# Second step of a fused attention and kernel-making convolution: k shifted by matrix products, correlation placed ahead of the applies, strided convolution split

**Trace summary.** How to read it: one execution, slowest core, us unless ns; L and a number is a source line. 1 busy time by engine, 2 the same in 40 slices (tenths; PEclk the granted TensorE clock), 3 DMA queues, 4 the chain that set the end, 5 groups by cost and what they waited for, 6 DMA issues and landing times.

```text
span 449.5 us, 8529 instructions
## 1 busy us (share of the span) xinstructions
PE 424.1 (94%) x3414; PEld 184.7 (41%) x3414; DVE 290.1 (65%) x710; ACT 208.5 (46%) x423; POOL 25.1 (6%) x37
## 2 busy tenths in 40 slices
PE   5898389889999999999999999999999999999996
PEld 2243126353346225623553345423462356345431
DVE  5885788838775885678576868487668426811322
ACT  1054407637564654485447546555546544621100
POOL 1000000100010001000010001000100000000000
PEclk9999779899999999999999999999999999999999
DMA  8900950388329952798159824993218521744244
GB/s 218 255 6 15 233 124 4 93 178 197 83 84 209 226 127 82 155 207 200 43 136 215 210 49 118 224 221 83 84 48 190 137 72 28 173 98 129 55 111 116
DMA packets 53847, 58.85 MB, mean 131 GB/s; under 512 B 6304, under 2 KB 43376, under 8 KB 52784
## 3 DMA queue, kind: packets, MB, share of 16 engines
q1 hardware_dynamic: 53472, 57.91, 54.6%
q10 hardware_dynamic: 336, 0.40, 0.3%
HBM read 17.95 MB, written 16.78 MB: 77 GB/s over the span
## 4 chain that ended last, share of the span: by engine, by line
PE 88%; DVE 7%; ACT 2%; issue 1%; POOL 0%; ACTq 0%; DVEq 0%; POOLq 0%
PE conv_ps L465 38%; PE wide L540 13%; PE mats L562 7%; PE wide L595 7%; PE wide L517 4%; PE mats L579 3%; PE conv_ps L654 3%; PE wide L552 2%; PE mats L568 2%; PE conv_ps L480 2%; PE mats L487 1%; DVE raw L881 1%; DVE x L773 1%; PE mats L489 1%; PE cols L475 1%
## 5 line engine op out<-in xcount | busy, mean ns | idle before, releaser
L465 PE MATMUL conv_ps<-band,conv_w 128*64 128x512 f32 x768 | 181.1, 602 | 0.6 <-ACT conv_w L1065 0.6
L465 PEld LDWEIGHTS conv_ps<-band,conv_w 128*64 128x64 f32 x768 | 48.4, 135 | 89.1 <-issue 84.2
L773 DVE SCALAR_TENSOR_TENSOR x<-conv_ps,x 128x512 f32<-128x512 f32 x64 | 43.7, 683 | 57.5 <-PE conv_ps L465 57.3
L1124 ACT ACTIVATE raw<-raw,neg_max 128x512 f32<-128x512 f32 x64 | 45.5, 711 | 69.5 <-DVE neg_max L949 64.2
L1055 ACT ACTIVATE band<-x,neg_mr,rstd 64x2048 f32<-64x2048 f32 x28 | 58.6, 2096 | 1.6 <-PE conv_ps L465 1.1
L540 PE MATMUL wide<-band,weight_sb 128*64 128x210 f32 (+3 forms) x240 | 58.4, 645 | 0.0
L1140 ACT ACTIVATE x<-wide,mean_x 128x512 f32<-128x512 f32 x64 | 38.9, 688 | 26.7 <-PE wide L595 26.6
L913 DVE BATCH_NORM_STATS2 bn<-x 128x6 f32<-128x512 f32 x64 | 39.6, 680 | 5.3 <-ACT x L1140 4.8
L881 DVE TENSOR_SCALAR_CACHE_REDUCE raw<-wide 128x512 f32<-128x512 f32 x64 | 40.3, 686 | 4.1 <-PE wide L517 3.7
L800 DVE BATCH_NORM_STATS2 bn<-xin 128x6 f32<-128x512 f32 x64 | 39.2, 677 | 2.8 <-DMA xin<-x 2.7
L929 DVE STREAM_TRANSPOSE raw<-raw 128x1024 f32<-128x1024 f32 x32 | 39.5, 1236 | 0.1
(11 more groups left out here) (99 smaller groups left out, 339.9 us busy)
## 6 DMA issues: line engine op xcount, KB each, us to landing
out<-x SPq DMA_DIRECT2D x124, 128.0 KB, 2.4
xin<-x SPq DMA_DIRECT2D x28, 512.0 KB, 8.4
band<-band SPq DMA_DIRECT2D x31, 260.0 KB, 4.1
band<-band SPq DMA_DIRECT2D x30, 243.8 KB, 4.2
kT<-kT SPq DMA_DIRECT2D x16, 196.0 KB
kT<-kT_ends SPq DMA_DIRECT2D x16, 196.0 KB
xin<-x SPq DMA_DIRECT2D x8, 192.0 KB, 4.5
weight_sb<-weights SPq DMA_DIRECT2D x1, 816.5 KB, 7.9
```

The costliest lines, as they stand in the source:

```text
L465: mm = nc.tensor.matmul(conv_ps[64 * h:64 * h + 64, c % CONV_BANKS, :], conv_w[slot][:, h, kw, :], band[slot][h][:, PPC * c:PPC * (c + 1), ...
L773: V.scalar_tensor_tensor(y, conv_ps[:, c % CONV_BANKS, :].rearrange("p (g w) -> p g w", w=W), 0.0, y, ALU.max, ALU.add).then_inc(y_out, 1)
L1124: A.activation(logits[:, n, i], logits[:, n, i], ACT.Exp, bias=neg_max[:, i:i + 1], accum_out=part[:, i, n:n + 1]).then_inc(exp_done, 1)
```

**Starting point.**

| what | value |
|---|---|
| median of 3 runs | 451.17 us (450.66 to 451.49) |
| the profiled execution's own time | 451.36 us |
| its span | 449.5 us |
| TensorE busy | 424.1 us (94%) |
| VectorE busy | 290.1 us (65%) |
| ScalarE busy | 208.5 us (46%) |
| chain that ended last: TensorE, VectorE, ScalarE | 88%, 7%, 2% |
| x1 out of PSUM, ScalarE, 128 x 512 | 688 ns each, 64 times |
| x1 statistics, VectorE, 128 x 512 | 680 ns each, 64 times |
| band normalised, ScalarE, 64 x 2048 | 2096 ns each, 28 times |

**Task.**

```python
x = x + L0(_gn(x))      # 1x1 convolutions phi, g (softmax over all) and theta, attention of channels, mask
x = x + L1(_gn(x))

def L1(x, w_qk, weight, temperature):
    qk = conv(x, w_qk, stride 3)                       # 42 x 42
    q, k = split(qk); q, k = l2_normalised(q), l2_normalised(k)
    attn = 5 x 5 shifts: sum over h, w of shifted q times k        # the correlation
    ak = conv(attn, weight); ak = ak / norm(ak)
    kern = weight + ak * temperature                   # one 3 x 3 kernel for each image
    return relu(conv(x, kern of the image, padding 1))
```

**Change tried.** In the second step alone, four shifted copies of k are made on TensorE, as products with a shifted identity into the free banks of `wide`, and copied to SBUF by VectorE; the DMAs stay for the other steps. There TensorE correlates image 0 ahead of the four apply rounds of image 1, and weight product, norm and placing stand between and after these rounds. VectorE makes the kernel between the statistics of x1; ScalarE takes x1 after the correlation, and squares the kernel between the first and the second pair of banks; GpSimd takes the kernel's root ahead of image 1's. Dummies are fewer: 0, 2 and 0 where 2, 3 and 1 stood, and those behind the applies fall away. The strided convolution is done in two parts (rows 0 to 4 and the rest) for every image, not only the first and the last.

```diff
-CONSTS = (("ident", P), ("blocks", 64), ...
+CONSTS = (("left", 2), ("ident", P), ("right", 2), ("blocks", 64), ...
...
                     q_halos(k)
-                    shift_k(k)
+                    if k:
+                        shift_k(k)
...
+            def move_k(j, bank):
+                src = kT[:, HALO] if j in (1, 3) else kT_ends[:, int(j > HALO)]
+                a = CONST_AT["ident"][0] + HALO - j
+                nc.tensor.matmul(wide[0:QP, bank, 0:2 * QB * C], const_sb[0:QP, a:a + QP],
+                                 src.rearrange("p h n c -> p (h n c)"), start=True, stop=True).then_inc(k_moved, 1)
...
                 await_band(b, 0)
-                if b in (0, B - 1):
+                if True:
                     cuts = (0, BAND_CUT // 3, None)
...
-                idle(2)
+                idle(0 if kern else 2)
...
-                idle(3)
+                idle(2 if kern else 3)
...
-                idle(1)
+                idle(0 if kern else 1)
...
+                if kern and not conv:
+                    pe.wait_ge(k_turned, per(k, 2, 1))
+                    move_k(1, 3)
...
+                if kern and not conv:
+                    pe.wait_ge(turned_out, per(k, 2, 1))
+                    move_k(3, 0)
+                    pe.wait_ge(k_turned, per(k, 2, 2))
+                    move_k(0, 1)
+                    pe.wait_ge(k_moved_out, 1)
+                    move_k(4, 3)
...
-                next(applied, None)
-                next(applied, None)
-                if kern:
-                    fill(1)
-                next(applied, None)
-                next(applied, None)
-                if kern:
-                    idle(1)
-                if kern:
-                    pe.wait_ge(k_shifted, per(k, 128, 128))
+                if kern and not conv:
+                    pe.wait_ge(k_moved_out, 4)
+                else:
+                    next(applied, None)
+                    next(applied, None)
+                    if kern:
+                        fill(1)
+                    next(applied, None)
+                    next(applied, None)
+                if kern:
+                    if k:
+                        pe.wait_ge(k_shifted, per(k - 1, 128, 128))
                     correlate()
                     correlate_last()
+                if kern and not conv:
+                    next(applied, None)
+                    next(applied, None)
+                    correlate_weight(k)
+                    next(applied, None)
+                    kernel_norms(k)
+                    next(applied, None)
+                    place_kernel(k)
+                    column_mean(1, y_own, t, y_mean)
+                    return
...
+                if kern and not conv:
+                    for n, j in enumerate((1, 3, 0, 4)):
+                        dve.wait_ge(k_moved, n + 1)
+                        V.tensor_copy(kT[:, j].rearrange("p h n c -> p (h n c)"),
+                                      wide[0:QP, (3, 0, 1, 3)[n], 0:2 * QB * C]).then_inc(k_moved_out, 1)
...
-                x1_stats_bn(range(0, 6))
+                second = kern and not conv
+                x1_stats_bn(range(0, 4))
+                if second:
+                    kernel_norm(k)
+                    make_kernel(k)
+                x1_stats_bn(range(4, 6))
                 if first:
                     y_link(x1_stats_bn(range(6, CHUNKS)))
                     own_stats(1, y_link, y_own)
+                if second:
+                    spread_kernel(k, 1 - slot)
...
-                take_x1(0)
-                take_x1(1)
-                take_x1(2)
-                take_x1(3)
+                if not kern or conv:
+                    for m in range(CHUNKS // 2):
+                        take_x1(m)
...
+                if kern and not conv:
+                    take_x1(0)
+                    square_kernel(k)
+                    take_x1(1)
+                    take_x1(2)
+                    take_x1(3)
...
                     inverse_root(inv_nrm[:], nrm[:], nrm_max, t - 1, nrm_inv)
+                if kern and not conv:
+                    inverse_root(kinv[:], knrm[:], knrm_max, t - 1, knrm_inv)
                 if first:
                     inverse_root(rstd[1][:], vareps[1][:], y_vareps, t, y_rstd)
```

More of the change, by code:

```diff
@@ L64 @@
 RUNS = (((0, QH // 2 + 1, 1), (2, QH // 2, 0)), ((0, QH // 2 + 1, 0), (1, QH // 2, 1)))
-CONSTS = (("ident", P), ("blocks", 64), ("own_block", 4), ("average", P), ("ones", P), ("fold", HALVES * C), ("qk_of", 2),
+CONSTS = (("left", 2), ("ident", P), ("right", 2), ("blocks", 64), ("own_block", 4), ("average", P), ("ones", P), ("fold", HALVES * C), ("qk_of", 2),
           ("same_out", K * C),
@@ L250, in build @@
         k_shifted = sem("k_shifted")
+        k_moved = sem("k_moved")
+        k_moved_out = sem("k_moved_out")
         corr_done = sem("corr_done")
@@ L1010, in step @@
                     moments(1, t, y_link, y_mean, mean[1], y_vareps)
-                if kern:
+                if kern and not second:
                     kernel_norm(k)
@@ L1152, in step @@
                                  ).then_inc(corr_out, 1)
+                if kern and not conv:
[4 more added lines that the diff above has]
+                    take_x1(3)
                 if not (first or kern):
                     store_end(act, 1)
-                if kern:
+                if kern and (conv or not first):
                     square_kernel(k)
@@ L1189, in step @@
                     inverse_root(rstd[0][:], vareps[0][:], x_vareps, t + 1, x_rstd)
-                if kern:
+                if kern and conv:
                     inverse_root(kinv[:], knrm[:], knrm_max, t - 1, knrm_inv)
```

**Estimate beforehand.** TensorE's convolutions fill the kernel from 122 us, so the second step's dependence chain to the first convolution sets the end. Start 6.5 + cold clock 2.3 + split 1.0 - dummies 0.5 = 9.3 us: 460.5 us, range 456 to 464.

**Outcome.** Slower: a run takes 2.2% more time than it did.

The changed kernel took 461.25 us (median of 4 runs, 459.53 to 462.19) against 451.25 us before: 1.0218 times as long, 95% interval 1.0201 to 1.0236. The profiled execution took 460.74 us, with a span of 458.9 us against 449.5 us.

A forecast was written before the change was run, and what follows sets the result against it.

The forecast's parts named there:

- Its mechanism: Second step: image 1's applies begin at 91.2 instead of 81.92 us, delaying band, ScalarE's kernel copy and first convolution; slower 0.88.
- The later start passes whole to the end: From 122 to 440 us TensorE is busy 316.9 of 318.0 us, so moving the first convolution moves the end equally.
- The start of the first convolution: Second step: first convolution starts at about 107.9 us, 6.5 us later, after image 1's band and ScalarE's 0.9 us copy.
- the band of image 1: ScalarE, second step: follows the factor at 104.8 us, takes 2.0 us, ends at 106.9 us; before, it ended at 99.81.
- The correlation ahead of it: Image 0, second step: operands through at about 86.2 us, correlation ends near 91.2 instead of 93.9 us, 2.7 us won.
- The cold start of the convolutions: First convolutions: TensorE has little to do from 98 us on, and a lower granted clock costs about 2.3 us.
- The split: Strided convolution in two parts took 7.29 us, whole 7.12 us; six more images split cost about 1.0 us.
- The dummies ahead of the strided convolution: Dummies taken out save up to 0.9 us there, half of which a lower clock may take back; 0.5 us in the sum.
- The shift of k: Second step: removes shift DMAs the correlation did not wait for, adds four products of 448 columns with four PSUM copies.
- The way to the other side: If image 1's band overlaps better and image 0's kernel alone sets the start, 448.6 us; faster given 0.09.

**Why the prediction was right.**

The prediction was 460.5 us (456 to 464); 461.25 us was measured. Its mechanism held: the new order holds back the first convolution, and TensorE makes none of it good. But several terms of its sum were off, and their errors nearly cancelled. That the sum, 9.3 us, came so close to the 9.4 us between the two profiled spans (10.0 us between the medians) is luck in part.

**The main cause** is the new order of the second step. Image 1's applies, put behind image 0's correlation, begin at 91.81 instead of 81.92 us, and with them image 1's statistics and band come late. ScalarE copies its half of image 0's kernel only after that band, in program order: the kernel is ready in PSUM at 100.28 us, the copy starts at 107.79 us, the first convolution at 108.75 instead of 101.40 us. With the order alone undone the kernel took 454.0 us instead of 461.25. With the new order and only ScalarE's copy put ahead of the band it took 455.75 us, so that wait is the greater part of the 7.25 us: of those 5.5 us, some may be the correlation's clock, which was higher in the profiled execution of that kernel, and about 4.9 us are left to the move by the two traces. What the rest of the order costs was not taken apart.

**The later start passes whole to the end.** The prediction said that TensorE, busy for 316.9 of 318.0 us behind the third step, can make nothing good. Right: it was 316.94 of 318.00 us again.

**The start of the first convolution** was put at 107.9 us, 6.5 us later; it was 7.35 us later. The term that was mis-sized is the band of image 1 that ScalarE makes ahead of its copy. The prediction gave it 2.0 us, from a chain in which the kernel before seemed to end it at 99.81 us. But there it ran from 97.81 until 100.42 us (98.32 + 2.10), and the chain only shows the end of its second piece as 0.64 us of issue. In the changed kernel it took 2.60 us (105.17 to 107.77). That is 0.6 of the 0.85 us; most of the rest is the band's start, at 105.17 instead of 104.8 us.

**The correlation ahead of it** was off in two steps that cancelled. It began at 85.01 us, sooner than the 86.2 reckoned, but lasted 6.80 instead of 5.04 us, since the granted clock over its first part was 0.69 where 1.00 had been granted before. It was to end 2.7 us sooner than before and ended 2.1 us sooner. Even these 0.6 us were gone behind the applies: ScalarE had taken the last of x1 out at 98.90 us, against 98.8 reckoned. The clock is not explained: with ScalarE's copy moved, TensorE was busy for the same 3.27 of 4.70 us around the correlation's start, and the granted clock there was 1.00 instead of 0.76.

**The cold start of the convolutions** was put at 2.3 us; it was 1.85 us (4.65 against 2.80 us). Two dummies in the wait removed it whole and brought 461.25 to 459.48 us. The Trainium skill ("TensorE: Matmul & The Clock Gate", What's actually happening) says that the clock follows how busy the engine has been recently, 1.2 or 2.4 GHz. The trace agrees: with 2.11 of 5.70 us busy ahead of the convolution the granted clock there was 0.50, the lower level, and 0.59 behind it; with the dummies, 4.98 of 5.70 us busy, it was 1.00 behind.

**The split** was put at 1.0 us and costs 0.24: the strided convolutions of successive steps are 47.91 us apart (171.93 - 124.02) instead of 47.87 (162.68 - 114.81), six times 0.04. The step that failed was to read the price from the second step (7.29 us in two parts) against the third (7.12 us whole). The kernel before also splits the last image's, and there, in the same full pipeline, it took 7.15 us.

**The dummies ahead of the strided convolution** were to save 0.5 us net and saved nothing. Without the first two, the second half of the logits began sooner, at 59.96 instead of 62.43 us, but lasted 3.86 instead of 1.23 us, at a granted clock of 0.50 until 62.4 us: from the logits to the strided convolution it is 10.63 us (67.60 - 56.97) instead of 10.51 (67.86 - 57.35).

**The shift of k** was taken as free of gain, since the correlation had not waited for the DMAs. In the old order that holds, and the products even cost 2.1 us there (454.0 us with them, 451.92 us with DMAs): they stand ahead of the applies on TensorE, as do VectorE's four copies. In the new order the correlation would wait for the DMAs until 86.00 us; with DMAs the kernel took 462.65 us against 461.25 with products, a difference within the spread of the runs.

**The way to the other side**, 448.6 us by a kernel that alone sets the start, did not come, for two reasons. ScalarE's place for the copy ties the kernel to the band, and even with the copy in front TensorE's own program (mean product and logits at 101.11 to 103.65 us) holds the convolution behind image 1's statistics. And the earlier correlation did not give an earlier kernel: the correlation ended at 91.80 instead of 93.89 us, but the kernel was ready at 100.28 instead of 99.75 us. From one to the other it took 8.5 instead of 5.9 us, as applies and statistics now stood between its own operations: 1.0 us until TensorE had done two rounds of apply, 1.5 us until VectorE had done two statistics and could take the kernel's norm, and 0.27 us by a slower placing. These rows of the changed kernel show the two waits (the norm lay ready at 96.15 us):

```profile
92.21 0.39 ACT L1194 ACTIVATE corr_last_sb<-mats,qk_scale 128x160 f32<-128x160 f32 x1
93.61 0.41 PE L497 MATMUL mats<-corr_sb,weight_sb 128*96 128x96 f32 x2
95.82 0.33 PE L505 MATMUL cols<-ksq,const_sb 96*96 96x1 f32 x2
96.43 1.29 DVE L945 BATCH_NORM_STATS2 bn<-x 128x6 f32<-128x512 f32 x2 [0.93 <-ACT x L1184]
97.63 0.14 DVE L854 TENSOR_SCALAR knrm<-cols 96x1 f32<-96x1 f32 x1
```

**What to carry to other kernels.**

Before two chains of dependent work change places, add up what hangs behind the last instruction of each: here the correlation, put first, had 8.5 us behind it until the kernel lay in PSUM (91.80 to 100.28 us), the applies, put second, 16 us until the band was made (91.81 to 107.77 us), and the short chain's result then lay ready for 7.5 us. Look in every engine's program for an instruction that is ready and stands behind one that waits; moving four copies ahead of one band brought the time from 461.25 to 455.75 us, about 4.9 us of it by the move itself. When operations of two chains are strewn among each other on one engine, each can wait for the other's: the kernel came no sooner, though its correlation ended 2.1 us earlier. Read how long an operation takes from its own row and not from its piece of a chain, which can stop short of its end. Dummies are worth their time where TensorE waits just ahead of dense work, and they need to be moved together with the wait.

**What the runs showed of the hardware that was not expected.**

The same stretch of program ran at different clocks in different executions. The first part of the correlation took 5.58 us in the changed kernel, at a granted clock of 0.69, and 3.91 us in the one with ScalarE's copy moved, at 1.00, though both have the same program up to there and start it at 85.0 and 85.2 us. In the 2.2 us ahead of it TensorE was busy for 0.78 and 0.79 us, at 1.00 in both. With two dummies ahead of the convolution, which stand behind the correlation, it took 5.59 us again. The repeats of the changed kernel spread over 2.7 us (459.53 to 462.19), those of the kernel before over 0.8 us (450.66 to 451.49) beside them; that the correlation's clock makes this spread was not tested.
